# Layer 1's experts interleaved with chunk 3's outputs and cross attention, in a two-layer decoder

## What was changed

The experts of all chunks become a list of 96 ticks, three for each of the 32 experts (`experts1`). The pieces of chunk 3's cross attention and the end of its output stage are put into the same list by tables (`pe_at`, `dve_at`, `act_at`, `pool_at`), so on each engine a tick holds first a piece of cross attention and then a third of an expert. Cross attention of chunk 3 takes ticks 0 to 43. While it lasts (15 experts, `WIDE`), the experts have one PSUM bank for `up` and one shared by `pick` and the output; later they have seven. For chunk 3 the maxima are subtracted on GpSimd for all 16 heads at once (`pool_shift1`), and one exponential replaces 16. Chunk 0's router and shared expert run between the parts of chunk 3's output stage, its statistics come earlier, and the cast of the expert weights moves from GpSimd to ScalarE. Among the steps of the recurrence, the masking of a piece is split: three of its four parts, then two steps, then the fourth part and the maxima; some other hand-overs there (`route0`, `out1_residual`, `residual1`) are moved by a few steps.

```diff
+        up1 = sx("up1", [P, E1, HID], BF16)
+        down1 = sx("down1", [P, 2, E1, D], BF16)
+        gap = sx("gap", [P, 1552])
...
+        NE = E1 * NT
+        WIDE = 15
+        TICKS = 3 * NE
+
+        def bank1(kind, n, k):
+            if n < WIDE:
+                return score_bank[0] if kind == "up" else ring[1]
+            if kind == "up":
+                return ((score_bank[1], ring[0]), (score_bank[2], score_bank[0]))[n % 2][k]
+            return ring[1] if kind == "pick" else y_bank[n % 2]
+
+        uses1 = [("pick", 0, 0)]
+        for n in range(NE + 1):
+            inner = [("up", n, 1), ("pick", n + 1, 0)]
+            output = [("y", n - 1, 0)]
+            uses1 += [("up", n, 0)] + (output + inner if n < WIDE else inner + output)
+        uses1 = [use for use in uses1 if 0 <= use[1] < NE]
+        bank_names = {use: str(bank1(*use)) for use in uses1}
+        prior1 = {use: next((u for u in reversed(uses1[:i]) if bank_names[u] == bank_names[use]), None) for i, use in enumerate(uses1)}
+
+        def bank1_free(pe, *use):
+            prior = prior1[use]
+            if prior is None:
+                pe.wait_ge(z.masked, per(NT - 1 if use[1] < WIDE else NT, NPC, 0))
+                pe.wait_ge(z.pT, 4 * B * (NT - 1 if use[1] < WIDE else NT))
+                pe.wait_ge(z.res, NT - 1 if use[1] < WIDE else NT)
+                return
+            kind, n, k = prior
+            if kind == "up":
+                pe.wait_ge(m1.relu, 2 * n + k + 1)
+            elif kind == "pick":
+                pe.wait_ge(m1.rin, n + 1)
+            else:
+                pe.wait_ge(m1.y_sb, n + 1)
+
+        SCORE, LATE = 9, 5
+        pe_at, dve_at, act_at, pool_at = {3: ("turn", 0, 0), 5: ("query", 0, 0)}, {0: ("residual", 0, 0), 2: ("apply", 0, 0), 6: ("query", 0, 0)}, \
+            {4: ("turn", 0, 0)}, {1: ("norm", 0, 0)}
+        for b in range(B):
+            t = SCORE + LATE * b
+            for j in range(4):
+                pe_at[t + j] = pe_at.get(t + j, ()) + ("score", b, j)
+                dve_at[t + 1 + j] = dve_at.get(t + 1 + j, ()) + ("mask", b, j)
+            pool_at[t + 5] = ("shift", b, 0)
+            act_at[t + 6] = act_at.get(t + 6, ()) + ("exp", b, 0)
+            for g in range(4):
+                pe_at[t + 7 + g] = pe_at.get(t + 7 + g, ()) + ("probs", b, g)
+                act_at[t + 8 + g] = act_at.get(t + 8 + g, ()) + ("probs", b, g)
+            pe_at[t + 12] = pe_at.get(t + 12, ()) + ("weigh", b, 0)
+            act_at[t + 13] = act_at.get(t + 13, ()) + ("heads", b, 0)
+            pe_at[t + 14] = pe_at.get(t + 14, ()) + ("back", b, 0)
+            dve_at[t + 15] = dve_at.get(t + 15, ()) + ("finish", b, 0)
+        LAST = SCORE + LATE * (B - 1) + 15
+        pe_at[LAST + 1], act_at[LAST + 2], pe_at[LAST + 3] = ("turn_heads", 0, 0), ("project", 0, 0), ("project", 0, 0)
+        dve_at[LAST + 4] = ("add", 0, 0)
+
+        def stages(at, t):
+            flat = at.get(t, ())
+            return [flat[i:i + 3] for i in range(0, len(flat), 3)]
+
+        def pe_cross1(pe, t):
+            c = NT - 1
+            for stage, b, j in stages(pe_at, t):
+                if stage == "turn":
+                    pe_turn1(pe, c)
+                elif stage == "query":
+                    pe_query1(pe, c)
+                elif stage == "score":
+                    pe_scores1(pe, c, b, [j])
+                elif stage == "probs":
+                    pe_probs1(pe, c, b, [j])
+                elif stage == "weigh":
+                    pe_weigh1(pe, c, b)
+                elif stage == "back":
+                    pe_back1(pe, c, b)
+                elif stage == "turn_heads":
+                    pe_turn_heads1(pe, c)
+                else:
+                    pe_project1(pe, c)
+
+        def dve_cross1(dve, t):
+            c = NT - 1
+            for stage, b, j in stages(dve_at, t):
+                if stage == "residual":
+                    dve_out1_residual(dve, c)
+                    dve_norm_stats(dve, c, z, chunk(c))
+                elif stage == "apply":
+                    dve_norm_apply(dve, c, z, chunk(c))
+                elif stage == "query":
+                    dve_query1(dve, c)
+                elif stage == "mask":
+                    dve_masked1(dve, c, b, [j])
+                elif stage == "finish":
+                    dve_finish1(dve, c, b)
+                else:
+                    dve_residual1(dve, c)
+                    dve.wait_ge(z.res, NT)
+
+        def act_cross1(act, t):
+            c = NT - 1
+            for stage, b, j in stages(act_at, t):
+                if stage == "turn":
+                    act_turn1(act, c)
+                elif stage == "exp":
+                    act_exp1(act, c, b)
+                elif stage == "probs":
+                    act_probs1(act, c, b, [j])
+                elif stage == "heads":
+                    act_heads1(act, c, b)
+                else:
+                    act_project1(act, c)
...
+        def pool_shift1(pool, b):
+            n = B * (NT - 1) + b
+            pool.wait_ge(z.mx, n + 1)
+            pool.tensor_tensor(p1[:, b % 2, :, :], p1[:, b % 2, :, :], mx1[:, b % 2, :].unsqueeze(2).to_broadcast([P, H, SC]),
+                               ALU.subtract).then_inc(z.shift, 1)
+
         def act_exp1(act, c, b):
             n = B * c + b
+            if c == NT - 1:
+                act.wait_ge(z.shift, b + 1)
+                act.activation(p1[:, b % 2, :, :], p1[:, b % 2, :, :], ACT.Exp).then_inc(z.ex, H)
+                return
             act.wait_ge(z.neg, n + 1)
...
-        def dve_masked1(dve, c, b):
+        def dve_masked1(dve, c, b, pieces=range(4)):
             mask = (mask1 if c else mask1c)
             n = B * c + b
-            if n >= 2:
+            if n >= 2 and 0 in pieces:
                 dve.wait_ge(z.ptr, 4 * (n - 1))
-            if n == 0:
+            if n == 0 and 0 in pieces:
                 dve.wait_ge(z.pm, 1)
                 dve.wait_ge(r.scr, 96 * NT)
-            for j in range(4):
+            for j in pieces:
                 m = 4 * n + j
                 dve.wait_ge(z.sc, m + 1)
                 dve.tensor_tensor(p1[:, b % 2, j:H:4, :], slot_bank(c, 2 + 4 * b + j)[:, 0:4 * SC].rearrange("p (g s) -> p g s", s=SC),
                                   mask[:, b, :].unsqueeze(1).to_broadcast([P, 4, SC]), ALU.add).then_inc(z.masked, 1)
+            if 3 not in pieces:
+                return
             dve.wait_ge(z.masked, 4 * n + 4)
             dve.tensor_reduce(mx1[:, b % 2, :], p1[:, b % 2, :, :], AX.X, ALU.max).then_inc(z.mx, 1)
+            if c == NT - 1:
+                return
             dve.wait_ge(z.mx, n + 1)
...
+        def pe_pick(pe, n):
+            c, e = n // E1, n % E1
+            pe.wait_ge(m1.wT, c + 1)
+            bank1_free(pe, "pick", n, 0)
+            pe.matmul(bank1("pick", n, 0), pick1[:, e, :], wgt_T[:, c % 2, :], start=True, stop=True).then_inc(m1.pick, 1)
+
+        def pe_up1(pe, n, k):
+            pe.wait_ge(m1.rin, n + 1)
+            bank1_free(pe, "up", n, k)
+            pe.matmul(bank1("up", n, k)[0:HP[k], :], up1[:, n % E1, k * P:k * P + HP[k]], rin[:, n % 2, :],
+                      start=True, stop=True).then_inc(m1.up, 1)
+
+        def pe_down1(pe, n):
+            pe.wait_ge(m1.sq, 2 * n + 2)
+            bank1_free(pe, "y", n, 0)
             for k in range(2):
+                m = pe.matmul(bank1("y", n, 0), down1[0:HP[k], k, n % E1, :], h2_bf[0:HP[k], n % 2, k, :], start=(k == 0), stop=(k == 1))
+            m.then_inc(m1.y, 1)
...
+        def pe_experts1(pe, t):
+
+            n, s = t // 3, t % 3
+            c, e = n // E1, n % E1
+            ahead = c + 1 < NT
+            if s == 0:
+                pe_up1(pe, n, 0)
+                if 0 < n < WIDE:
+                    pe_down1(pe, n - 1)
+            elif s == 1:
+                pe_up1(pe, n, 1)
+                if e == 1 and c:
+                    pe_back_y(pe, c - 1)
+                if e == 3 and ahead:
+                    pe_route1(pe, c + 1, 1)
+                if e == 4 and ahead:
+                    pe_shared_up(pe, c + 1, 0)
+                if e == 6 and ahead:
+                    pe_shared_up(pe, c + 1, 1)
+                if e == 7 and ahead:
+                    pe_shared_down(pe, c + 1)
+                if n + 1 < NE:
+                    pe_pick(pe, n + 1)
+            else:
+                if n >= WIDE:
+                    pe_down1(pe, n - 1)
+                if e == 2 and ahead:
+                    pe_route1(pe, c + 1, 0)
+                if e == 5 and ahead:
+                    pe_route1(pe, c + 1, 2)
...
+        def dve_rin(dve, n):
+            dve.wait_ge(m1.pick, n + 1)
+            if n >= 2:
+                dve.wait_ge(m1.up, 2 * (n - 1))
+            dve.tensor_tensor(rin[:, n % 2, :], x1_T[:, (n // E1) % 2, :], bank1("pick", n, 0), ALU.mult).then_inc(m1.rin, 1)
+
+        def dve_experts1(dve, t):
+
```

(256 more changed lines are left out.)

201 lines of the change are left out of this document (79 added, 122 removed).

## The computation

```python
x = x + L0_attn(layernorm(x))
x = x + L0_xattn(layernorm(x), ctx)
x = x + L0_ffn(layernorm(x))
x = x + L1_attn(layernorm(x))     # step(): Sa = S a; S = S exp(w) + Sa b + v k; o = S r
x = x + L1_xattn(layernorm(x), ctx)
x = x + L1_ffn(layernorm(x))

# L1_attn after the scan: group norm of each head, gate, output projection
normed = ((gm - mu) * rsqrt(var + GN_EPS)) * gn_w + gn_b
return (normed * g) @ W_o.T + b_o

# L1_xattn: q, k with rotary positions
scores = einsum('bqhd,bkhd->bhqk', q, k) / sqrt(D) + mask
out = einsum('bhqk,bkhd->bqhd', softmax(scores), v)
return out @ wo.T + bo

# L1_ffn: 8 experts of 176 hidden units, two of them for each token, and a shared one
scores = sigmoid(xf @ gate_w.T); top 2 of scores + expert_bias
h = square(relu(bf16((xf * score) @ w_up[e].T)))
routed_out = bf16(h @ w_down[e].T)
out = sum of the two routed_out + square(relu(xf @ shared_w_up.T)) @ shared_w_down.T
```

## Baseline

| | |
|---|---|
| time, median of 3 runs | 1651.16 us (1646.68 to 1651.69) |
| profiled execution, its own time | 1656.69 us |
| its span | 1655.0 us |
| TensorE matmuls (PE) | 1324.5 us busy, 80% |
| VectorE (DVE) | 1033.8 us busy, 62% |
| ScalarE (ACT) | 652.3 us busy, 39% |
| GpSimd (POOL) | 447.4 us busy, 27% |

### Profiler output for the unedited kernel

One profiled execution on the slowest core, in us unless ns is written; L12 is line 12 of the kernel. 1 busy time (PEld: TensorE's weight loads), 2 busy tenths in 40 slices (PEclk: granted clock), 3 DMA queues, 4 the chain that ended last, 5 costly groups with the idle time before them and its releaser, 6 DMA issues.

```text
span 1655.0 us, 22934 instructions
## 1 busy us (share of the span) xinstructions
PE 1324.5 (80%) x7820; PEld 722.5 (44%) x7820; DVE 1033.8 (62%) x3008; ACT 652.3 (39%) x1369; POOL 447.4 (27%) x854
## 2 busy tenths in 40 slices
PE   5999999999999997998446944966377876488887
PEld 2434444444443433666324623643266664373221
DVE  5566666664555540232997998899788776333553
ACT  0355555554545552334022212312153433154444
POOL 2232321000000000001564665465444343001222
PEclk8799999998989997999767956976566656565555
DMA  3000000000000010127015205210402000000000
GB/s 94 14 16 2 15 17 17 1 16 1 1 15 2 2 52 29 52 64 159 13 38 109 77 26 96 64 46 26 93 3 61 1 8 13 7 1 1 7 7 13
DMA packets 63427, 52.92 MB, mean 32 GB/s; under 512 B 6272, under 2 KB 51104, under 8 KB 63152
## 3 DMA queue, kind: packets, MB, share of 16 engines
q1 hardware_dynamic: 55000, 36.38, 9.4%
q10 hardware_dynamic: 8312, 15.09, 3.1%
HBM read 37.23 MB, written 8.39 MB: 28 GB/s over the span
## 4 chain that ended last, share of the span: by engine, by line
DVE 30%; PE 21%; issue 3%; ACT 3%; SPq 2%; DMA 1%; POOL 1%; ACTq 0%; POOLq 0%; DVEq 0%
DVE terms L1066 5%; DVE terms L1071 5%; DVE hist L1074 4%; DVE sums L1069 3%; PE st_bank L780 2%; PE st_bank L1342 2%; PE st_bank L1531 2%; PE st_bank L770 2%; DVE x_sb L836 1%; PE pv_bank L770 1%; SPq L983 1%; DVE o_seq L1111 1%; DVE mx L1418 1%; DVE xn L546 1%; DVE dots L1028 1%
## 5 line engine op out<-in xcount | busy, mean ns | idle before, releaser
L638 ACT ACTIVATE probs<-st_bank 128x512 f32<-128x512 f32 (+3 forms) x576 | 273.4, 527 | 226.0 <-PE st_bank L470 222.6
L470 PE MATMUL st_bank<-q_t,k_t 32*128 32x512 f32 (+4 forms) x1152 | 353.9, 574 | 7.0 <-ACT probs L638 5.8
L470 PEld LDWEIGHTS st_bank<-q_t,k_t 32*128 32x128 f32 (+1 forms) x1152 | 121.3, 182 | 181.4 <-ACT probs L638 120.7
L450 PE MATMUL smax_bank<-k_t,q_t 32*128 32x512 f32 (+3 forms) x490 | 181.5, 577 | 6.4 <-DMA k_t<-qk_f 5.6
L663 POOL TENSOR_SCALAR sdev<-meanvar 128x4 f32<-128x4 f32 x24 | 5.7, 236 | 524.1 <-DVE meanvar L540 524.1
L450 PE MATMUL mix_bank<-k_t,q_t 32*128 32x512 f32 (+3 forms) x270 | 141.4, 605 | 0.0
L490 PE MATMUL pv_bank<-probs,v_aug 128*32 128x512 f32 (+4 forms) x1152 | 136.2, 545 | 2.6 <-ACT heads_T L650 1.8
L450 PE MATMUL st_bank<-k_t,q_t 32*128 32x512 f32 (+3 forms) x264 | 136.2, 597 | 0.1
L780 PEld LDWEIGHTS st_bank<-down,hidden 128*128 128x128 f32 x1024 | 121.9, 196 | 19.2 <-issue 12.1
L780 PE MATMUL st_bank<-down,hidden 128*128 128x128 f32 x1024 | 122.4, 279 | 5.1 <-DVE x_sb L836 5.1
L580 DVE TENSOR_REDUCE mx<-smax_bank 128x1 f32<-128x512 f32 x127 | 84.1, 686 | 48.1 <-PE smax_bank L450 24.4
(11 more groups left out here) (357 smaller groups left out, 2647.1 us busy)
## 6 DMA issues: line engine op xcount, KB each, us to landing
seqs<-scr_seq SPq DMA_DIRECT2D x40, 256.0 KB, 7.0
up<-in_up ACTq DMA_DIRECT2D x28, 256.0 KB, 2.9
down<-in_down ACTq DMA_DIRECT2D x28, 256.0 KB, 3.2
scr_seq<-dense SPq DMA_DIRECT2D x24, 256.0 KB, 2.3
q_t<-qk_f SPq DMA_DIRECT2D x32, 64.0 KB, 2.1
k_t<-qk_f SPq DMA_DIRECT2D x16, 73.6 KB, 2.2
x_sb<-in_x SPq DMA_DIRECT2D x4, 256.0 KB, 2.6
rope<-in_rope SPq DMA_DIRECT2D x1, 1024.0 KB, 6.0
```

Of the source, the lines that this page charges most:

```text
L450: m = pe.matmul(to[:, 0:w], q_t[at, g, qt * P:(qt + 1) * P], k_t[at, g, 0:w], start=True, stop=True)
L470: pe.matmul(score_banks[u % 3][0:kn, 0:T - q0], k_t[at, g, k0:k0 + kn], q_t[at, g, q0:T], start=True, stop=True).then_inc(a.st, 1)
L638: act.activation(probs[0:kn, q % NPR, k, 0:T - q0], score_banks[u % 3][0:kn, 0:T - q0], ACT.Exp).then_inc(a.ex, 1)
```

## Measured

Faster: a run takes 2.7% less time than it did.

The changed kernel took 1609.91 us (median of 4 runs, 1606.22 to 1624.33) against 1651.43 us: a ratio of 0.9726, 95% interval 0.9659 to 0.9793, or 41.5 us less. Its profiled execution took 1608.88 us with a span of 1606.8 us, 48.2 us under the span before.

What follows compares the result with a forecast made beforehand. VectorE's recurrence was taken to set the pace until about 1390 us, then TensorE at nearly its lower clock level. Gains of 27 us idle time and about 15 us in the recurrence summed to -42 us: 1609 us, 8 times in 10 between 1583 and 1638.

Steps and rivals of the forecast that it cites:

- The recurrence was to give 15 us: In the recurrence, three VectorE waits total 27.9 us; splitting masked pieces and moving others gives about 15 us back.
- TensorE's idle time was to fall by 27 us, to 35: From 1400 us to the end, experts of chunks 0 to 2 fill gaps; 35 of 62 us idle remain.
- 18 us into the first 15 experts: TensorE idle time left in the first 15 experts, sharing one bank for pick and output: 18 us, 1.2 each.
- 5 us into the other 17: TensorE idle time left in the other 17 experts: 5 us.
- 8 us ahead of them all: TensorE idle time left before the first tick: 8 us.
- 4 us at the end: TensorE idle time left at the end of the kernel: 4 us.
- The round through one bank: First 15 experts: pick, product, two down matmuls, rounding in turn, say 4.4 us each, against about 7.5 us of TensorE work.
- The feared way to end slower: Narrow phase serializes all engines: 45 ticks at 3.7 us, other 51 at 1.65, end at 1665 us; slower given 0.04.
- TensorE's 193 us of work were to stay: From 1400 us to the end, TensorE's 193 us busy time stays, as no large matmul is added or removed.

Runs made afterwards that it cites:

- The two halves alone: Kernel before with only the recurrence's new order: 1639.33 us; changed kernel with the old order in the recurrence, only the end new: 1634.47 us.

## Afterwards

### Why the prediction was right

The prediction of 1609 us (1583 to 1638) met the measured 1609.91 us. That it came within 1 us is luck: the changed kernel's four runs spread over 18 us, and terms of the sum were off by more. TensorE's idle time gave 8 us more than forecast, its busy time 6.6 us that had no term, and a later start of the recurrence took 10.1 us back in the profiled execution. The main cause is the one it named: after the recurrence TensorE sets the pace, and the experts of chunks 0 to 2, which don't depend on chunk 3, fill the gaps in chunk 3's chain. TensorE's idle time behind the last step of the recurrence fell from 65.9 to 31.1 us. With everything of the change kept but the cross attention run ahead of the experts, the kernel took 1637.77 us, 27.9 us more than the interleaved one; and it was only 1.6 us faster than the old kernel with nothing but the new order in the recurrence. So the interleaving carries the gain in time at the end. The filled gaps are about half of it: behind the recurrence the kernel with cross attention ahead was idle for 50.2 us, 19.1 us more than the interleaved one, and busy for 213.3 us, 20.9 us more, at a granted clock of 0.53 against 0.60 (in the times 10.8 us of these 40.0 are hidden, as the interleaved one's recurrence started later in its trace). Whether the interleaving brings that clock isn't shown: the three interleaved kernels were busy there for 192.4, 201.9 and 206.1 us, the three others for 199.0, 203.0 (with four matmuls more) and 213.3 us.

- **The recurrence was to give 15 us.** It gave 14.2 us: with only VectorE's work in the recurrence reordered, the time fell from 1653.49 to 1639.33 us, and from the first to the last step the recurrence took 588.2 instead of 604.0 us. Steps of the recurrence now run while TensorE computes what the next hand-over needs. Three waits that held VectorE for 17.2, 6.1 and 4.6 us (masked scores, the router's sum, the output stage's residual) were 12.8, 1.4 and 1.8 us, from 1000 us on, where the prediction counted them. That is 11.9 us of the 15, and two new waits of 4.1 and 2.9 us stand against it. The total was met with help that the prediction didn't name: other waits got shorter too, so that VectorE's idle time in the recurrence fell by 9.7 us (80.7 to 71.0), and its own instructions took 6.1 us less (523.3 to 517.2). No run shows why they did.

- **TensorE's idle time was to fall by 27 us, to 35.** It fell by 34.8 us, to 31.1 (counted from the last step of the recurrence, with 65.9 us before; the prediction counted from 1400 us, with 62). The total was near, but the reason given for its parts was wrong. The prediction put 18 us into the first 15 experts, since one bank for pick and output makes each expert a round of several engines, and 5 us into the other 17, which have more banks, with 8 us ahead of them all and 4 us at the end. Measured were 8.6 us ahead, 7.8 us in the first 15, and 14.7 us in the other 17 with the end. The round through one bank fits into the 7.0 us that an expert takes there, 105.5 / 15, because the pieces of cross attention give TensorE other work. The feared way to end slower, 45 ticks of 3.7 us there, didn't come either: a tick took 2.3 us. Behind tick 43 these pieces are used up, and with seven banks TensorE waits again. The chain of waits shows it:

```profile
1536.55 0.74 DVE h_bf L1813 x2
1537.29 0.78 DVE stats L538 x4
...
1538.44 0.23 POOL sdev L664
...
1538.76 1.03 POOL rstd L666
1539.79 1.14 POOL y_acc L1807
...
1540.97 1.12 PE mix_bank L1691 x4
```

From 1536 to 1541 us the chain goes through VectorE's squares and statistics and GpSimd's `rstd`, and only then comes the addition that TensorE's transposes of `y_acc` (L1691) wait for. GpSimd executes in order, so the addition stands behind the norm of the next chunk. This wait cost 2.9 us. Two others for `y_acc`, without a norm ahead of them, cost 0.9 us and, behind the last expert, 2.0 us; one for the router's weights cost 2.0 us.

- **TensorE's 193 us of work were to stay.** The work stays, its time doesn't. Behind the recurrence TensorE was busy for 199.0 us before, for 192.4 us in the changed kernel, and for 206.1 us with the same end behind the old recurrence, at the same idle time (30.1 us). The number of matmuls is the same, 690; the granted clock was 0.60 against 0.56 on the mean, and eight score matmuls took 1.92 us at 0.50 and 1.04 us at 1.00. The prediction took this term as a constant; it moves by more than 10 us from trace to trace, and the range had to cover that. The same happens ahead of the recurrence, which started 10.1 us later in the changed kernel's trace than before.

- **What stays open.** The two halves alone gave 14.2 and 19.0 us, together 33.2, and the whole change 41.5. The 8 us between them are of the size of the busy term, and the traces put the shortfall of the end alone there and not into waits. They are also within the noise: the interval of the whole change's ratio, 0.9659 to 0.9793, is 22 us wide. Whether an earlier end gets a higher clock by rule or by chance, no run shows.

### What to carry to other kernels

Where a stage is a chain over several engines, look for work that doesn't depend on it and put it between the chain's pieces on every engine in the same order; here shortening the chain without it gained next to nothing in time, and two PSUM banks were enough for it. Count the idle time of the engine that sets the pace, stretch by stretch; here most of what was left among the experts stood where the filler had run out, not where the buffers were few. And count its busy time at more than one granted clock: filled time can come back as slower work. A wait of an in-order engine can be shortened by moving the producer's request ahead or the consumer a few steps back; but check what the moved instruction now waits for.

### What the runs showed of the hardware

The same instructions, recorded as busy without a gap, got different clocks in two executions. In the changed kernel TensorE worked without a gap from 1440 us at the lower level (0.50), then the clock rose to full, and it fell back in a stretch with a gap:

```profile
1460.00:1465.00 5.00, 5.00 (x22) 3.47 (x20) 2.97 (x5) 1.12 (x3) 0.29 (x1) 0.50 0.00 0
1465.00:1470.00 5.00, 5.00 (x30) 3.08 (x31) 1.45 (x4) 3.88 (x8) 3.07 (x2) 0.89 0.00 0
1470.00:1475.00 5.00, 5.00 (x60) 3.75 (x59) 1.25 (x4) 3.12 (x7) 0.00 (x0) 1.00 0.01 3
1475.00:1480.00 5.00, 5.00 (x27) 2.90 (x27) 4.06 (x5) 2.34 (x5) 3.41 (x2) 1.00 0.00 0
1480.00:1485.00 5.00, 4.04 (x36) 2.46 (x39) 2.29 (x7) 3.15 (x5) 0.00 (x0) 0.81 0.01 2
1485.00:1490.00 5.00, 5.00 (x37) 3.83 (x29) 2.01 (x11) 1.19 (x2) 2.39 (x3) 0.50 0.00 0
```

With the same end behind the old recurrence the clock stayed at 0.50 from 1457 to 1507 us, with TensorE recorded as busy throughout. The Trainium skill says of this clock, in "TensorE: Matmul & The Clock Gate", Part 1, that the default state is throttled and that activity releases the throttle. The first trace agrees with that in so far as the clock rose behind work recorded without a gap (1440 to 1465 us); the second doesn't as far as its records tell: a stretch recorded as full, of cross attention and experts in turn, stayed at the lower level.

One subtraction over 128 x 1232 elements on GpSimd took 2.25 us:

```profile
L1464 POOL TENSOR_TENSOR p<-p,mx 128x1232 f32<-128x1232 f32 x4 | 9.0, 2249 | 21.4 <-DVE mx L1440 21.4
```

while its additions of 128 x 512 (`y_acc`), 0.42 of that size, took 1.17 us each, 0.52 of that time.
